# Second expert stage: a rotated TensorE loop, another order of the adapter products, and half of a copy on ScalarE

## The diff under test

TensorE's step is cut into `main1` and `finish1` (the last two products of y), and the loop is rotated so that it turns between the two. Experts' numbers are loaded at other places. The adapter product of the next rows (`next_xa`) is put ahead of that of hidT (`ha`) in TensorE's order, in the banks' order and in ScalarE's order. The copy of the second half of hidT out of PSUM goes from VectorE to ScalarE.

```diff
         def ffn1_step(r, G=True, N=True):
...
-                    + [(f"g1_{g}", 2), (f"u1_{g}", 3)] * G + [(f"ha_{d}", 4)] + [(f"xa_{n}", 7)] * N
+                    + [(f"g1_{g}", 2), (f"u1_{g}", 3)] * G + [(f"xa_{n}", 7)] * N + [(f"ha_{d}", 4)]
...
# ScalarE, step1
                 if G:
                     silu1(stage, i, 0, g)
-                for half, (lo, hi) in enumerate(((0, 4), (4, FB1))):
-                    stage.wait_emptied(act, f"hT{half}_{d}", i)
+                stage.wait_full(act, f"hT1_{d}", i)
+                stage.empty(copy(hidT[:, 4:FB1, :], psum[5][:, 0:(FB1 - 4) * P].rearrange("p (f t) -> p f t", f=FB1 - 4)),
+                            f"hT1_{d}")
+                stage.wait_emptied(act, f"hT0_{d}", i)
+                stage.wait_emptied(act, f"hT1_{d}", i)
+                for lo, hi in ((0, 4), (4, FB1)):
                     copy(hidT_hi[:, lo:hi, :], hidT[:, lo:hi, :]).then_inc(hT_hi_ready, 1)
                 if N:
                     next_rows(stage, i, n)
                 if G:
                     silu1(stage, i, 1, g)
+                if N:
+                    next_xa(stage, i, n)
                 stage.wait_full(act, f"ha_{d}", i)
...
-                if N:
-                    next_xa(stage, i, n)
...
# TensorE
-            def step1(stage, i, r, expert, done, landed=None, G=True, N=True):
+            def main1(stage, i, r, expert, done, landed=None, G=True, N=True, ahead=()):
+
                 g, d, n = r + 1, r, r + 2
                 s = d % 2
                 if G:
                     made(pe, "xaT", g, stage, i)
-                    gate_up1(stage, i, 0, g, expert, between=lambda: expert(d))
+                    gate_up1(stage, i, 0, g, expert)
...
                 if N:
                     next_rows(stage, i, n, landed)
+                expert(d)
+                if N:
+                    expert(n)
                 if G:
-                    gate_up1(stage, i, 1, g, expert, between=(lambda: expert(n)) if N else None)
+                    gate_up1(stage, i, 1, g, expert)
+                if N:
+                    next_xa(stage, i, n, expert(n))
                 e_d = expert(d)
                 stage.wait_emptied(pe, f"hT0_{d}", i)
                 stage.wait_emptied(pe, f"hT1_{d}", i)
...
-                if N:
-                    next_xa(stage, i, n, expert(n))
                 stage.claim(pe, f"y_{d}", i)
                 pe.wait_ge(hT_lo_ready, (done - 1) * 2 + (2 * d + 2))
                 down1(range(4))
+                for t in ahead:
+                    expert(t)
...
                 down1(range(4, FB1))
+
+            def finish1(stage, i, d, expert, ahead=()):
+                s = d % 2
+                e_d = expert(d)
+                for t in ahead:
+                    expert(t)
                 stage.wait_emptied(pe, f"haT_{d}", i)
...
-            with pe.Fori(0, LOOPS1) as i:
-                expert = experts_from(i * 2 + TILES0, E - 1)
-                for r in range(2):
-                    step1(ffn1, i, r, expert, i * 2 + 1, i * 16 + 32)
-            expert = experts_from(TILES0 + 2 * LOOPS1, E - 1)
+            main1(ffn1, 0, 0, first, 1, 32)
+            with pe.Fori(0, LOOPS1 - 1) as j:
+                expert = experts_from(j * 2 + TILES0, E - 1)
+                finish1(ffn1, j, 0, expert, (2,))
+                main1(ffn1, j, 1, expert, j * 2 + 1, j * 16 + 32, ahead=(4,))
+                finish1(ffn1, j, 1, expert)
+                main1(ffn1, j + 1, 0, lambda t: expert(t + 2), j * 2 + 3, j * 16 + 48)
+            expert = experts_from(TILES0 + 2 * LOOPS1 - 2, E - 1)
+            finish1(ffn1, LOOPS1 - 1, 0, expert, (2,))
+            main1(ffn1, LOOPS1 - 1, 1, expert, 2 * LOOPS1 - 1, 16 * (LOOPS1 + 1), ahead=(4,))
+            finish1(ffn1, LOOPS1 - 1, 1, expert)
             for r, G, N in ffn1_last:
-                step1(ffn1_tail, 0, r, expert, 2 * LOOPS1 + 1, 16 * (LOOPS1 + 2), G, N)
+                main1(ffn1_tail, 0, r, lambda t: expert(t + 2), 2 * LOOPS1 + 1, 16 * (LOOPS1 + 2), G, N)
+                finish1(ffn1_tail, 0, r, lambda t: expert(t + 2))
...
# VectorE, step1
-                for half, (lo, hi) in enumerate(((0, 4), (4, FB1))):
-                    stage.wait_full(dve, f"hT{half}_{d}", i)
-                    stage.empty(dve.tensor_copy(hidT[:, lo:hi, :],
-                                                psum[4 + half][:, 0:(hi - lo) * P].rearrange("p (f t) -> p f t", f=hi - lo)),
-                                f"hT{half}_{d}")
+                stage.wait_full(dve, f"hT0_{d}", i)
+                stage.empty(dve.tensor_copy(hidT[:, 0:4, :], psum[4][:, 0:4 * P].rearrange("p (f t) -> p f t", f=4)), f"hT0_{d}")
```

## The program it belongs to

```python
base_g = jnp.einsum('bsh,hi->bsi', x, base_gate)
base_u = jnp.einsum('bsh,hi->bsi', x, base_up)
for e in range(E):
    g = base_g + x @ gate_A[e] @ gate_B[e] * SCALING
    u = base_u + x @ up_A[e] @ up_B[e] * SCALING
    h = jax.nn.silu(g) * u
    oe = h @ base_down + h @ down_A[e] @ down_B[e] * SCALING
    we = jnp.sum(routing * (sel == e), axis=-1)
    out = out + we[..., None] * oe
```

## The kernel as it stood

| What | Value |
|---|---|
| median of 3 executions | 640.97 us (637.63 to 641.98) |
| the profiled execution's own time | 644.23 us |
| its span in the trace | 642.3 us |
| TensorE matmuls busy | 489.8 us (76%) |
| VectorE busy | 320.4 us (50%) |
| ScalarE busy | 243.1 us (38%) |
| GpSimd busy | 200.8 us (31%) |
| TensorE busy from 500 to 550 us | 46.12 of 50 us, granted clock 1.00 |
| VectorE / ScalarE busy from 500 to 550 us | 30.01 / 22.73 of 50 us |

### Profiler output for the unedited kernel

How to read it: one execution, slowest core, us unless ns; L and a number is a source line. 1 busy time by engine, 2 the same in 40 slices (tenths; PEclk the granted TensorE clock), 3 DMA queues, 4 the chain that set the end, 5 groups by cost and what they waited for, 6 DMA issues and landing times.

```text
span 642.3 us, 10060 instructions
## 1 busy us (share of the span) xinstructions
PE 489.8 (76%) x2961; PEld 385.4 (60%) x2962; DVE 320.4 (50%) x710; ACT 243.1 (38%) x530; POOL 200.8 (31%) x193
## 2 busy tenths in 40 slices
PE   2698896398888950567866958688899999989982
PEld 2555674284444430446646847577788878877872
DVE  4958675634212225264643483146556655565550
ACT  2645773042222230223511534444444444444440
POOL 4000000106700015050002020356667666766651
PEclk9778997559999995888976888879999999999997
DMA  7980000024982222985103222544544444444513
GB/s 228 336 281 1 16 0 0 1 91 130 361 249 70 73 72 70 223 172 101 42 7 132 115 115 98 190 152 134 147 125 109 136 144 116 113 140 146 139 17 83
DMA packets 39524, 78.28 MB, mean 122 GB/s; under 512 B 4616, under 2 KB 31248, under 8 KB 39440
## 3 DMA queue, kind: packets, MB, share of 16 engines
q0 software_dynamic: 11840, 45.36, 25.9%
q1 hardware_dynamic: 27664, 32.67, 15.5%
HBM read 58.22 MB, written 20.84 MB: 123 GB/s over the span
## 4 chain that ended last, share of the span: by engine, by line
PE 52%; DVE 15%; issue 12%; DMA 11%; ACT 7%; POOL 1%; SPq 0%; DVEq 0%; POOLq 0%; ACTq 0%
PE bank L1109 18%; PE bank L1483 9%; PE bank L1102 7%; PE bank L1281 5%; DMA rings<-in_ctx 5%; ACT att L856 4%; DMA rings<-expert_inputs 3%; PE bank L1476 2%; DVE rings L1963 2%; PE bank L1429 2%; PE bank L1430 2%; PE bank L1431 2%; DMA X<-in_x 1%; PE bank L1477 1%; DVE wB_parts L1832 1%
## 5 line engine op out<-in xcount | busy, mean ns | idle before, releaser
L1949 DVE TENSOR_TENSOR early<-bank,proj 128x512 f32<-128x512 f32 (+1 forms) x92 | 53.9, 617 | 39.2 <-PE bank L1477 35.5
L780 POOL TENSOR_TENSOR early<-early 128x512 f32<-128x512 f32 (+1 forms) x46 | 52.6, 1145 | 60.5 <-ACT early L1049 30.9
L1102 PE MATMUL bank<-ident,rings 128*128 128x128 f32 x174 | 33.8, 305 | 44.2 <-issue 20.2
L685 POOL TENSOR_TENSOR rstd<-var_eps,minus_half 128x8 f32<-128x8 f32 x4 | 6.6, 1662 | 173.8 <-DVE var_eps L1594 173.8
L1281 PE MATMUL bank<-region,small_rings 128*128 (+1 forms) x96 | 50.9, 616 | 7.6 <-issue 6.6
L1102 PEld LDWEIGHTS bank<-ident,rings 128*128 128x128 f32 x174 | 22.6, 156 | 49.0 <-issue 38.8
L1476 PE MATMUL bank<-wB_parts,xaT_hi 128*128 x92 | 41.3, 449 | 11.2 <-issue 9.2
L1483 PE MATMUL bank<-base_down_hi,hidT_hi 128*128 128x256 f32 x161 | 49.3, 306 | 0.0
L1109 PEld LDWEIGHTS bank<-att,rings 128*128 128x128 f32 x322 | 38.2, 193 | 15.2 <-issue 15.2
L1109 PE MATMUL bank<-att,rings 128*128 x322 | 41.0, 279 | 8.3 <-DVE rings L1963 8.3
L1102 PEld LDWEIGHTS bank<-ident,early 128*128 128x128 f32 x233 | 31.0, 153 | 26.8 <-issue 14.8
(11 more groups left out here) (266 smaller groups left out, 1123.2 us busy)
## 6 DMA issues: line engine op xcount, KB each, us to landing
base_rows<-proj SPq DMA_DIRECT2D x8, 896.0 KB, 3.5
region<-in_L_ffn_gate_B POOLq DMA_DIRECT2D x2, 1792.0 KB, 16.0
region<-in_L_ffn_up_B POOLq DMA_DIRECT2D x2, 1792.0 KB, 16.1
rings<-expert_inputs SPq DMA_DIRECT2D x24, 128.0 KB, 2.1
expert_outputs<-yrow SPq DMA_DIRECT2D x24, 128.0 KB, 1.7
rings<-in_ctx SPq DMA_DIRECT2D x8, 256.0 KB, 4.3
expert_inputs<-yrow SPq DMA_DIRECT2D x2, 1024.0 KB, 7.8
region<-in_L_ffn_gate_w SPq DMA_DIRECT2D x2, 1024.0 KB, 9.5
```

Of the source, the lines that this page charges most:

```text
L780: pool.tensor_tensor(hid[:, t % 2, lo:hi], act_g[:, t % 2, lo:hi], hid[:, t % 2, lo:hi], ALU.mult).then_inc(hid1_ready, 1)
L1102: ins = pe.transpose(out[0:blk.shape[1], at:at + rows], blk, idt[0:rows, 0:rows])
L1949: stage.empty(tt(dst[:, g % 2, lo:hi], psum[2 * half + a][:, 0:hi - lo], gu_rows[:, g % 2, a, lo:hi], ALU.add), f"{name}{half}_{g}")
```

## Forecast, written ahead of the run

The prediction took TensorE to set the second expert stage's length (46.12 of 50 us busy). Some 1.2 us over ten passes gave 12 us, less 1 us for unrolled passes: 11 us slower, 652 us, range 641 to 662.

## Measured

The edit cost 2.8% of the run time.

The changed kernel takes 658.8 us (657.6 to 663.4), the kernel before 641.5 us in the same measurement. The ratio is 1.028, with a 95% interval of 1.020 to 1.036: it is slower by 17 us. The profiled execution of the changed kernel has a span of 657.1 us, against 642.3 us; before the stage's steps it ran 4 us ahead of the old one (the adapter products of its first step start at 425.02 instead of 429.06; in the traces of all the kernels here they start between 425.0 and 431.4 us), and from there to the end of the products with base_down in the last step but one it took 214.3 us (425.02 to 639.29) instead of 194.9 us (429.06 to 623.98). So the whole loss is in the second expert stage.

What follows compares the result with a forecast made beforehand.

Steps and rivals of the forecast that it cites:

- The wait: Second expert stage, each step: adapter products start at 511.5 instead of 510.63, 0.9 us more per step, 1.8 us per pass.
- the half copy: ScalarE's half of the hidT copy, ahead of the hidT_hi copies and the rows: about 0.5 us.
- The turn: Turn of TensorE's loop and loads: matmuls put ahead cover between nothing and 1.0 us a pass (0.70 and 0.26 us idle).
- the sum: Second expert stage: +0.8 to +1.8 us a pass, some 1.2 us over ten passes, less 1 us for unrolled passes: 11 us.
- The rival: Second expert stage: turn vanishes, rows come in time, each of 20 steps gains 0.5 us: 631 us; faster by over 1%: 0.15.
- The first half: Turn of the loop, in the 631 us case: the sequencer runs far ahead during down1 and the turn vanishes.
- The second: Adapter products, in the 631 us case: ScalarE delivers the copied rows before TensorE comes for them.

## Afterwards

### Why the prediction was right in direction and short in size

**What made it slower.** The main cause is the adapter product of the next rows, put in front of that of hidT on TensorE. Its input is copied out of PSUM by ScalarE, behind silu, half of the hidT copy and both hidT_hi copies. With only the order put back the changed kernel took 628.7 us instead of 658.8 us, and with only the order changed the old kernel took 665.8 instead of 641.3 us. So the order costs 24 to 30 us. It does so in two ways. First, a longer wait: where a step does not begin at a turn, the adapter products start 4.22 us after its first matmul instead of 3.33 us, and a pass of two steps at the full clock takes 19.29 us, against 17.35 us with the order put back. Second, a lower clock: the trace of the changed kernel has the granted clock at 0.94 from 440 to 600 us, where the kernel before has 1.00, and in 8 of 23 steps the same twelve matmuls take 2.5 to 2.7 us instead of 1.5 us. Filling TensorE's wait for the rows with useless matmuls brought the clock back to 1.00 and the time to 650.4 us.

**The wait was foreseen, with its size.** The prediction added up ScalarE's queue and let the adapter products start 0.9 us later in each step, 1.8 us in a pass of two; measured were 0.89 us in the kind of step that it read, and 1.91 us a pass when only the order was changed. It set the half copy at about 0.5 us; it takes 0.47 us. When ScalarE copied the rows ahead of the hidT copies, with nothing changed on TensorE, the wait was gone and the changed kernel took 639.1 us instead of 658.8 us. So the place in ScalarE's queue made the wait, and not the front product as such.

**The turn was foreseen between two bounds.** The prediction said that the nine matmuls ahead of the turn would cover between nothing and all of about 1.0 us. With the rotation alone a pass took 17.34 us instead of 18.23 us and the kernel 631.8 us: 0.89 us, near the upper bound. The rotation was worth more than the middle that the sum took. How it came to that was not quite as foreseen. Not all of the idle time was covered: 0.5 us of 1.0 us a pass was left, most of it in the middle of a step, where two numbers are loaded one behind the other, a place that the prediction did not look at. And the wait for hidT became a little shorter (4.1 instead of 5.2 us from 440 to 600 us). Nor is it so that the rotation removes no turn: the loop has nine passes instead of ten.

**The step that failed.** The sum was "+0.8 to +1.8 us a pass; some 1.2 us over ten passes give 12 us", less 1 us. For passes at the full clock it is close: 19.29 us against 18.23 us, +1.06 us. But it let every matmul keep its duration. Passes in which the clock fell took 20.38 us, another 1.09 us. Six falls came in such passes. The last two came where the loop ends and no turn follows, and cost 1.5 us each (the step from 604.79 to 615.66, for one, took 10.9 us, against 9.3 us with the wait filled). That is 9.6 us in that trace, and filling the wait gave back 8.4 us of the time. It is the term that the sum lacked: 652 us were forecast, 658.8 us measured. That this lies inside the range of 641 to 662 us is in part luck, since the upper end was not put there for the clock. With the wait filled, so without this term, the kernel took 650.4 us, near the forecast, because two small errors stood against each other: the wait was sized a little too low and so was the gain of the rotation. The profile before had a warning: from 500 to 550 us TensorE was busy for 46.12 of 50 us at a clock of 1.00, and from 400 to 450 us, around the idle times at the start of the stage (2.73 us and 1.20 us the first two), for 39.75 of 50 us at 0.86:

```profile
400.00:450.00 50.00, 39.75 (x228) 34.34 (x227) 20.78 (x36) 21.23 (x46) 22.86 (x21) 0.86 0.49 165
```

A change that lengthens idle time puts the clock at risk, and a forecast of it needs a term for that, or a wider upper end.

The Trainium skill has this in "TensorE: Matmul & The Clock Gate", section "HAM oscillation — how this bites in real kernels": a kernel whose TensorE waits between bursts drops to the lower clock and comes back, in every round of its loop. The trace of the changed kernel agrees from 485 to 607 us (clock 0.66 to 0.69 in stretches of 5 us around the slow blocks of every second step, 1.00 in the steps between); there the wait was for DMA, here it is one of 1.39 us for ScalarE. The old kernel with only the order changed had waits as long and fell in 2 steps only, so the pattern is not bound to come in every round.

**The rival.** The strongest way to the other side was 631 us, if the turn vanished and ScalarE had the rows in time. The first half nearly happened. The second did not, and it was the larger. The two did not come together when ScalarE copied the rows first either: the rows were in time, but the idle time at the turn grew to 0.87 us, and the kernel took 639.1 us.

**The two parts of the loss add up.** The order cost 30.1 us beside the rotation and 24.5 us without it. Take off the falls of the clock (9.6 us, and 2 times 1.5 us), and 20.5 and 21.5 us are left: nearly the same wait in both. A fall cost less in the changed kernel's loop (1.09 us) than where the loop ends or with only the order changed (1.5 us). The likely reason is that the slower matmuls ahead of the turn hide the idle time there: a turn behind a fall shows none, one at the full clock 0.18 us and a first product that counts 0.26 us more, together the difference of 0.44 us.

### What to carry to other kernels

Before a product is moved to the front on TensorE, look up where the copy that feeds it stands in the other engine's queue, and add up what lies ahead; where it stands last, leave the product, or move the copy as well and measure what the move costs elsewhere (here 639.1 us with both moved, 628.7 us with the old order). When a change makes TensorE wait longer, count the wait and then ask whether the granted clock holds: a few useless matmuls in the gap show what the clock is worth. Judge the parts of a change one by one: here the rotation was worth 9 us and hidden under an order that cost 30 us.

### What the runs showed of the hardware

**The idle time at the turn seems to follow from one wait ahead of it.** Behind the first twelve products with base_down TensorE's program waits for ScalarE's copy of ha; then come three transposes, nine matmuls, the turn with two loads of experts' numbers, and the first product of `finish1`. Where TensorE stood idle ahead of that product, it came at nearly the same distance from the end of the copy of ha, 2.65 to 2.85 us at every turn of the loop. For one turn of each: 2.77 us with the order put back (500.79 to 503.56), 2.78 us with the rotation alone (501.41 to 504.19), 2.76 us in a full-clock pass of the changed kernel (465.78 to 468.54) and 2.75 us with the rows copied first (485.66 to 488.41). With the wait filled, where the profile shows no idle time, it came after 2.54 us (506.40 to 508.94) and 2.61 us at the most. That is less than any of the others, so the distance is not quite fixed, and why is open. The idle time is what the matmuls between leave of it. With the rows copied first, ScalarE copied ha later against TensorE's work, behind the second silu and xa, so the matmuls covered less. I read this as the sequencer standing at that wait and running ahead of the matmuls only from there; no run changed that wait alone, so it is argued from the traces and not shown by an experiment. The Trainium skill, in "Advanced Engine Details and Errata", section "Control Flow Timing", puts a compare-and-branch at about 108 ns; by that figure, as an estimate, the jump itself would be a small part of the 0.70 us that a turn of the old kernel showed. No run was made to take the turn and the loads apart, but one trace does it. With the rows copied first, the last pass leaves the loop instead of turning; the same matmuls stand ahead and the same two loads follow, and the first product of `finish1` comes 2.11 us after the copy of ha (593.22 to 595.33) instead of 2.75 us:

```profile
595.33 0.39 PE L1531 MATMUL bank<-wdB_parts,haT_hi 128*128 x1 [0.23 <-issue]
```

So the way back to the loop's start, with all that the program does for it, is worth 0.64 us there, and the two loads are not the main part. What in it besides the jump takes the time is not shown; behind the loop the loads' addresses no longer depend on its counter either.

**The clock can fall in a loop that repeats exactly.** The changed kernel ran its first passes at the full clock, and from 482 to 607 us the clock fell in every second step, the one with an unbroken wait of 1.39 us (the other steps waited 0.64 us, behind an idle time of 0.50 us for the loads). Behind the loop that idle time is gone and every wait unbroken: in the next step, with a wait of 1.38 us, the clock fell too, and in the one after it, with 1.44 us, it did not. And the kernel with only the order changed had a wait of 1.39 us and one of 1.19 us in each pass and fell twice in all. What decides whether a wait is followed by a fall is open.
